# Expert tokens gathered six experts ahead into eight buffers, with the expert loops written out

## The edit

There are eight token buffers in place of four: the attention stage's `xn`, `qT`, `oT` and `x2T`, two each. Tokens are gathered six experts ahead, and meta nine ahead in place of six. `oT` and `x2T` become gather buffers, `yT` takes the place of `o_sb`, and the four projection matrices and `vblk` lie in one allocation. The reload of a W1 buffer waits for the hidden products that used it, that of a W2 buffer for the output products. The expert loops on SyncE, VectorE, ScalarE and TensorE are written out for all 48 experts instead of running as hardware loops over groups of eight.

```diff
 W = 8
-LOOPS = E // W
+XG = 8
-META = 6
-AHEAD = 3
+META = 9
+AHEAD = 6
+LEAD = 3
...
-        xg = [xn[:, 0, :], xn[:, 1, :]] + [qT[:, a].rearrange("p c t -> p (c t)") for a in range(2)]
+        xg = [xn[:, 0, :], xn[:, 1, :]] + [t[:, a].rearrange("p c t -> p (c t)") for t in (qT, oT, x2T) for a in range(2)]
+        yT = o_sb[:].rearrange("p a (c t) -> p a c t", c=S // 2)
...
-            with sp.Fori(1, LOOPS) as it:
-                for i in range(W):
-
-                    sp.wait_ge(s["y2_ps"], W * it + i - W + 1)
-                    load_weights(W * it + i, i)
+            for e in range(W, E):
+
+                sp.wait_ge(s["h_ps"], 2 * (e - W) + 2)
+                load_w1(e)
+                sp.wait_ge(s["y2_ps"], e - W + 1)
+                load_w2(e)
...
                 pool.wait_ge(meta_in[e % W], 16 * (e // W) + 16)
-                if e >= 4:
-                    pool.wait_ge(s["xg_ps"], e - 3)
-                pool.indirect_dma_start(xg[e % 4], None, normed,
+                if e >= XG:
+                    pool.wait_ge(s["xg_ps"], e - XG + 1)
+                pool.indirect_dma_start(xg[e % XG], None, normed,
...
-            for e in range(AHEAD):
+            for e in range(LEAD):
                 gather_meta(e)
             for e in range(AHEAD):
                 gather_tokens(e)
-            for e in range(AHEAD, META):
-                gather_meta(e)
+                if e + LEAD < META:
+                    gather_meta(e + LEAD)
             for e in range(E):
                 if e + AHEAD < E:
                     gather_tokens(e + AHEAD)
...
-            turn_tokens(0, 0, 0)
-            for i in range(W):
-                expert(0, i, False)
-            with pe.Fori(1, LOOPS - 1) as it:
-                for i in range(W):
-                    expert(it, i, False)
-            for i in range(W):
-                expert(LOOPS - 1, i, True)
-            output(E - 1, W - 1)
-            turn_back(E - 1, W - 1)
+            turn_tokens(0)
+            hidden(0, 0)
+            turn_tokens(1)
+            hidden(0, 1)
+            for e in range(1, E):
+                hidden(e, 0)
+                output(e - 1)
+                if e + 1 < E:
+                    turn_tokens(e + 1)
+                hidden(e, 1)
+                turn_back(e - 1)
+            output(E - 1)
+            turn_back(E - 1)
```

More of the change, by code:

```diff
@@ L150, in build @@
         meta_in = [ctx.enter_context(nc.semaphore(f"meta_in{i}")) for i in range(W)]
-        xg_in = [ctx.enter_context(nc.semaphore(f"xg_in{i}")) for i in range(4)]
+        xg_in = [ctx.enter_context(nc.semaphore(f"xg_in{i}")) for i in range(XG)]
         xall = sb("xall", [P, NT, D])
-        wq, wk, wv, wo = (sb(n, [P, KC, D]) for n in ("wq", "wk", "wv", "wo"))
+        proj = sb("proj", [P, 4 * KC * D + B * KC * NCH * 3 * DV])
+        wq, wk, wv, wo = (proj[:, i * KC * D:(i + 1) * KC * D].rearrange("p (k n) -> p k n", k=KC) for i in range(4))
         kblk = sb("kblk", [P, B * KC, FLAT])
-        vblk = sb("vblk", [CH, B, KC * NCH, 3 * DV])
+        vblk = proj[0:CH, 4 * KC * D:].rearrange("p (b q w) -> p b q w", b=B, q=KC * NCH)
         wrT = sb("wrT", [P, KC, E])
@@ L215, in build @@
         lval_by_step, lidx_by_step = (a[:].rearrange("p g (s w) -> p (g s) w", s=LT) for a in (lval, lidx))
-        w1 = [sb(f"w1_{i}", [P, S, KC, M]) for i in range(W)]
-        w2 = [sb(f"w2_{i}", [P, S, 2, KO]) for i in range(W)]
+        w1 = [sb(f"w1_{i}", [P, S, KC, M])[:] for i in range(W)]
+        w2 = [sb(f"w2_{i}", [P, S, 2, KO])[:] for i in range(W)]
         b2T = sb("b2T", [P, S // 2, E])
-        yT = sb("yT", [P, 2, S // 2, P])
         slot_of = sb("slot_of", [P, E], U32)
@@ L274, in load_x, with load_w1, load_w2 @@
                              ).then_inc(x_in[2 * b + u], 16)
-            def load_weights(e, i):
+            def load_w1(e):
                 for sl in range(S):
-                    sp.dma_start(w1[i][:, sl], W1[one(e, 1)][0][sl].rearrange("(p c) m -> p c m", c=KC)
-                                 ).then_inc(w_in[i], 16)
-                sp.dma_start(w2[i][:], W2[one(e, 1)][0].rearrange("s (p c) k -> p s c k", c=2)).then_inc(w_in[i], 16)
+                    sp.dma_start(w1[e % W][:, sl], W1[e][sl].rearrange("(p c) m -> p c m", c=KC)
+                                 ).then_inc(w_in[e % W], 16)
+            def load_w2(e):
+                sp.dma_start(w2[e % W], W2[e].rearrange("s (p c) k -> p s c k", c=2)).then_inc(w_in[e % W], 16)
             def store_normed(b, j, u):
@@ L291, in _ @@
                 else:
-                    sp.dma_start(dst[:], src.rearrange("(k p) n -> p k n", p=P)).then_inc(s[sem], 16)
+                    sp.dma_start(dst, src.rearrange("(k p) n -> p k n", p=P)).then_inc(s[sem], 16)
             load_x(0, 0)
@@ L295, in _ @@
                 load_x(i // 2, i % 2)
-            for i in range(W):
-                load_weights(i, i)
+            for e in range(W):
+                load_w1(e)
+                load_w2(e)
             with sp.Fori(0, B) as b:
@@ L421, in gather_tokens @@
                 pool.wait_ge(meta_in[e % W], 16 * (e // W) + 16)
-                if e >= 4:
-                    pool.wait_ge(s["xg_ps"], e - 3)
-                pool.indirect_dma_start(xg[e % 4], None, normed,
+                if e >= XG:
+                    pool.wait_ge(s["xg_ps"], e - XG + 1)
+                pool.indirect_dma_start(xg[e % XG], None, normed,
                                         bass.IndirectOffsetOnAxis(ap=meta[:, e, 0:1].bitcast(U32), axis=0)
-                                        ).then_inc(xg_in[e % 4], 16)
+                                        ).then_inc(xg_in[e % XG], 16)
             def scatter(e):
@@ L791, in _, with turned @@
             dve.tensor_copy(slot_of[:], bank[0][:, 0:E]).then_inc(s["slots_ready"], 1)
-            def turned(e, v):
+            def turned(e):
                 dve.wait_ge(s["xg_ps"], e + 1)
-                dve.tensor_copy(xgT[:, v, :, :], bank[2][:, D * v:D * v + D].rearrange("p (c t) -> p c t", c=KC)
-                                ).then_inc(s["xg_sb"], 1)
-            def biased(e, v):
+                dve.tensor_copy(xgT[:, e % 2, :, :], bank[2][:, D * (e % 2):D * (e % 2) + D]
+                                .rearrange("p (c t) -> p c t", c=KC)).then_inc(s["xg_sb"], 1)
@@ L802, in biased @@
+            def biased(e):
                 dve.wait_ge(s["y2_ps"], e + 1)
-                if past(e, 2):
+                if e >= 2:
                     dve.wait_ge(s["back_ps"], e - 1)
                 for c in range(S // 2):
-                    dve.tensor_scalar(yT[:, v, c, :], bank[3 - 2 * v][:, c * P:(c + 1) * P],
-                                      b2T[:, c:c + 1, one(e, 1)].rearrange("p c e -> p (c e)"), None, ALU.add
-                                      ).then_inc(s["yT_sb"], 1)
@@ L810, in weigh @@
-            def weigh(e, i):
+                    dve.tensor_scalar(yT[:, e % 2, c, :], bank[3 - 2 * (e % 2)][:, c * P:(c + 1) * P],
+                                      b2T[:, c, e:e + 1], None, ALU.add).then_inc(s["yT_sb"], 1)
+            def weigh(e):
                 dve.wait_ge(s["back_ps"], e + 1)
-                if past(e, 2):
+                if e >= 2:
                     dve.wait_ge(s["scattered"], 16 * (e - 1))
-                dve.tensor_scalar(yo[:, i % 2, :], bank[0][:, 0:D], meta[:, one(e, 1), 1:2].rearrange("p a w -> p (a w)"), None, ALU.mult
+                dve.tensor_scalar(yo[:, e % 2, :], bank[0][:, 0:D], meta[:, e, 1:2], None, ALU.mult
@@ L816, in weigh @@
                                   ).then_inc(s["yo_ready"], 1)
[L818 to L826, removed]
-            for i in range(W):
-                expert(0, i, False)
-            with dve.Fori(1, LOOPS - 1) as it:
-                for i in range(W):
-                    expert(it, i, False)
@@ L832, in _ @@
-            for i in range(W):
-                expert(LOOPS - 1, i, True)
-            biased(E - 1, (E - 1) % 2)
-            weigh(E - 1, W - 1)
+            turned(0)
+            turned(1)
+            for e in range(1, E):
+                biased(e - 1)
+                if e + 1 < E:
+                    turned(e + 1)
+                weigh(e - 1)
+            biased(E - 1)
+            weigh(E - 1)
         @block.scalar
@@ L942, in _ @@
             act.preload_act_table(ACT.Gelu)
-            def expert(it, i):
-                e = W * it + i
+            for e in range(E):
                 for m in range(NM):
                     act.wait_ge(s["h_ps"], 2 * e + m // 4 + 1)
-                    if m == 0 and past(e, 2):
+                    if m == 0 and e >= 2:
                         act.wait_ge(s["y2_ps"], e - 1)
-                    act.activation(hT[:, i % 2, m, :], h_psum[i % 2][:, m, :], ACT.Gelu,
-                                   bias=b1T[:].rearrange("p n c -> p (n c)")[:, one(NM * e + m, 1)]
```

(35 more changed lines are left out.)

## The program it belongs to

```python
x = x + tanh(g_xattn[0]) * xattn(layernorm(x), ctx_1024, ...)     # 16 heads, causal
xf = layernorm(x).reshape(4096, 256)
vals, idx = top_k((xf @ Wr.T).T, 128)                 # 48 experts, 128 tokens each
w = softmax(vals, axis=-1)
xg = xf[idx]
h = gelu(einsum('ecd,esdm->ecsm', xg, W1) + b1[:, None])          # 4 slices of 256
y = einsum('ecsm,esmk->ecsk', h, W2) + b2[:, None]
out = zeros_like(xf).at[idx.reshape(-1)].add((y.reshape(48, 128, 256) * w[..., None]).reshape(-1, 256))
x = x + tanh(g_ffn[0]) * out.reshape(4, 1024, 256)
```

## Where the time went without the edit

| what | value |
|---|---|
| median of three runs | 690.5 us |
| profiled execution, own time | 689.49 us |
| profiled execution, span | 687.8 us |
| TensorE busy | 570.9 us (83%) |
| VectorE busy | 396.4 us (58%) |
| GpSimd busy | 260.0 us (38%) |
| hidden matmuls (line 1162), mean of one | 285 ns |
| DMA share, 420 to 460 us | 0.93, at 260 GB/s |
| DMA share, 500 to 540 us | 0.94, at 266 GB/s |
| DMA share, 620 to 660 us | 0.60, at 146 GB/s |

### Profiler output for the unedited kernel

The page is one execution under the profiler, slowest core; times in us unless marked ns, Lnnn a source line. Parts: engine busy times, 40 slices in busy tenths (PEclk is TensorE's granted clock), DMA queues, the critical chain, the costliest instruction groups (busy, mean ns, idle before and its releaser), DMA issues. The chain is left out here.

```text
span 687.8 us, 16040 instructions
## 1 busy us (share of the span) xinstructions
PE 570.9 (83%) x4510; PEld 502.1 (73%) x4510; DVE 396.4 (58%) x1284; ACT 304.2 (44%) x879; POOL 260.0 (38%) x440
## 2 busy tenths in 40 slices
PE   4789999999999999985000798988999989899992
PEld 3568888888888888873000788887888888888991
DVE  3657679999999999999996122222122222222221
ACT  0346666666666666652002233433333333333440
POOL 3446611111111111112121465555565665656641
PEclk9789999999999999995555799999999999999997
DMA  8990000200020002000101299998899999999321
GB/s 238 361 355 13 17 17 18 78 16 15 15 76 15 15 15 76 15 17 28 57 0 46 62 245 265 267 270 237 233 255 261 248 262 264 270 268 252 77 40 22
DMA packets 79692, 91.17 MB, mean 133 GB/s; under 512 B 8453, under 2 KB 53158, under 8 KB 79654
## 3 DMA queue, kind: packets, MB, share of 16 engines
q1 hardware_dynamic: 67455, 76.88, 34.5%
q0 software_dynamic: 10752, 12.64, 11.2%
q10 hardware_dynamic: 1447, 1.18, 0.8%
HBM read 75.21 MB, written 15.47 MB: 132 GB/s over the span
## 5 line engine op out<-in xcount | busy, mean ns | idle before, releaser
L1162 PE MATMUL score_ps<-xT,w 128*128 128x128 f32 x1536 | 200.2, 285 | 0.5 <-DVE xT L797 0.5
L950 ACT ACTIVATE probT<-score_ps,b1T 128x128 f32<-128x128 f32 x384 | 109.9, 368 | 193.3 <-PE score_ps L1162 193.3
L1162 PEld LDWEIGHTS score_ps<-xT,w 128*128 128x128 f32 x1536 | 192.5, 200 | 1.1 <-DVE xT L797 0.9
L433 POOL DMA_INDIRECT out_dram<-x,meta x48 | 77.3, 1611 | 105.0 <-DVE x L815 93.2
L806 DVE TENSOR_SCALAR yT<-bank,b2T 128x128 f32<-128x128 f32 x96 | 29.2, 346 | 115.5 <-PE bank L1176 110.9
L1050 PE MATMUL score_ps<-kblk,qT 128*128 (+3 forms) x256 | 80.0, 452 | 2.5 <-DVE prob L604 1.3
L360 POOL TENSOR_SCALAR ln_var<-ln_mv 128x1 f32<-128x1 f32 x64 | 14.1, 220 | 173.0 <-DVE ln_mv L655 146.6
L1096 PE MATMUL score_ps<-vblk,probT 124*128 (+4 forms) x640 | 74.3, 272 | 0.0
L1096 PEld LDWEIGHTS score_ps<-vblk,probT 124*128 124x128 f32 (+1 forms) x640 | 74.0, 192 | 0.1
L815 DVE TENSOR_SCALAR x<-bank,meta 128x256 f32<-128x256 f32 x48 | 23.2, 484 | 85.8 <-PE bank L1186 82.2
L1050 PEld LDWEIGHTS score_ps<-kblk,qT 128*128 128x128 f32 x256 | 44.7, 197 | 26.5 <-issue 18.8
(11 more groups left out here) (166 smaller groups left out, 852.1 us busy)
## 6 DMA issues: line engine op xcount, KB each, us to landing
w<-in_L_ffn_W_dram SPq DMA_DIRECT2D x240, 256.0 KB, 4.2
xall<-in_x_dram SPq DMA_DIRECT2D x8, 512.0 KB, 10.0
normed<-x SPq DMA_DIRECT2D x32, 128.0 KB, 1.7
out_dram<-xall SPq DMA_DIRECT2D x8, 512.0 KB, 3.4
table<-prob ACTq DMA_DIRECT2D x2, 384.0 KB, 4.9
meta<-table,slot_of POOLq DMA_INDIRECT x48, 3.7
out_dram<-x,meta POOLq DMA_INDIRECT x48
xn<-normed,meta POOLq DMA_INDIRECT x24
```

Source lines behind the costliest of these rows:

```text
L433: pool.indirect_dma_start(out_rows, bass.IndirectOffsetOnAxis(ap=meta[:, e, 0:1].bitcast(U32), axis=0), yo[:, e % 2, :], None, compute_op= ...
L950: act.activation(hT[:, i % 2, m, :], h_psum[i % 2][:, m, :], ACT.Gelu, bias=b1T[:].rearrange("p n c -> p (n c)")[:, one(NM * e + m, 1)]).t ...
L1162: mm = pe.matmul(h_psum[v][:, m, :], w1[i][:, sl, k, c::2], xgT[:, v, k, :], start=(k == 0), stop=(k == KC - 1))
```

## Measured

New time over old: 1.0056, so slower.

Over 20 runs of each, the changed kernel takes a median of 691.77 us (687.4 to 698.21) against 687.45 us (683.84 to 692.65) before: a ratio of 1.0056, 95% interval 1.0035 to 1.0078. One execution of the changed kernel, the one of 698.21 us, was in a slower state of the chip and is left out of the ratio. The profiled execution took 691.11 us, its span is 689.3 us.

A forecast was written before the change was run, and what follows sets the result against it. Gather waits held TensorE; without them, serial scatters would bind just above TensorE's 5.45 us. Forty experts going from 6.1 to about 5.7 us would give 16 us, the start costing about nothing: likeliest 674 us, range 664 to 687.

The forecast's parts named there:

- A gather that lands late no longer holds TensorE: Expert stage: gathering tokens six experts ahead with eight buffers keeps late gathers from stopping TensorE, which waited 21.5 us.
- If every gather wait went, 21.5 us would be saved: Expert stage from 415 us: upper saving without gather waits; serial scatters leave about 16 us over forty experts.
- the scatter's landing: Serial scatters while weights load: quieter ones land in 4.3 to 4.9 us, giving mean steps of 5.6 to 5.7 us.
- The early W1 reload: Expert weight loads: W1's reload starts a few microseconds sooner, buys nothing by itself and makes the DMA queues fuller.
- The other side: Expert stage: fuller queues stretch scatters, giving about 725 us, or 690 us if milder, to 6.0 us; slower 0.06.
- two rows with steps of 5.96 and 7.00 us: Serial scatters before the change: landings of 5.16 and 6.20 us, the next scatter beginning 0.8 us later.
- Writing the loops out should matter little: Expert loops: little effect expected, since the unlooped last experts already step at 5.45 us.

## Looking back

### Why the prediction was wrong

**The main cause of the outcome.** The prediction was 674 us (664 to 687), and the kernel took 691.77. The change removed one limit, and a second one of nearly the same length took over: the serial scatters. In the changed kernel each scatter waits for the landing of the one before, and 30 of the 31 from 420 to 620 us start 0.80 us after it, with their data ready since 2.8 us or more. They land in a median of 5.7 us there, which makes a step of about 6.5 us against TensorE's own 5.45 us. TensorE then waits for VectorE, and VectorE for the scatters. With the changed kernel's scatters split into two chains of the same size and number, which may overlap, the time fell from 691.77 to 661.12 us.

**"A gather that lands late no longer holds TensorE."** Right: the 21.5 us of gather waits are gone. But in their place came 15.0 us of waits for VectorE, which itself waited 153.4 us for scatters to land.

**"If every gather wait went, 21.5 us would be saved", less a third for the scatters.** This step failed, and its failing term is the scatter's landing. I took 4.3 to 4.9 us, a step of 5.6 to 5.7, and so a gain of 16 us over forty experts that had stepped at 6.1. It was 5.7 us, a step of 6.5, longer than before. The landing depends on what else the DMA engines carry at that moment. With W1 not reloaded it was 3.9 us (DMA share 0.46), and the kernel, still with one chain, took 662.17 us. It was 4.3 us with gathers and reloads put back and only the loops written out, 5.7 us in the changed kernel, and about 6 us with two chains (share 1.00). The Trainium skill, "DMA: Bandwidth & Descriptors", section "Queues, rings and completion order", says that each DMA engine takes turns between the queues that have work for it; the 3.9 us without and 5.7 us with W1 loads agree, though no run here shows the turns themselves.

The queues were not fuller on the mean: from 420 to 620 us the DMA engines moved 257 GB/s before and 255 GB/s after. What changed is which transfer meets the weight loads. Counted from the start times of the packets in both traces, 420 to 600 us: in the kernel before, 181 GB/s of weights moved while a scatter was in flight and 244 GB/s while a gather was; in the changed kernel it was 215 and 188. The early W1 reload does not explain this alone (below), and why the loads came to lie on the scatters stays open.

**Why the time came out the same.** From the starts of the scatters between 420 and 620 us the step was 6.15 us before and 6.52 us after. When the loads end the changed kernel's chain catches up: from 616.48 us to the last scatter at 679.77 us, 13 steps take 4.87 us each. So the mean over all 48 experts is 6.00 us before and 6.03 us after.

**The other side was named.** The prediction said that a stretch of the scatter step to 6.0 us would give 690 us. It was 6.03 us and 691.77 us. The hit is in part luck: 6.0 us was the mean step of the kernel before too, so the sum says little more than that an unchanged step gives an unchanged time. The prediction had two rows with steps of 5.96 and 7.00 us and took them for the slow end. In the kernel before they were exceptions: only 3 of the 33 scatters from 420 to 620 us followed a landing so closely.

**The gathers were a limit of their own in the kernel before, and an echo in another.** GpSimd issues the gather of expert e + 3 behind the scatter of e - 1, in one queue, so a scatter that waits also delays the gathers behind it. With tokens three ahead and W1 reloaded early the gather waits were such an echo: one chain of scatters gave 21.9 us of them and 693.19 us; two chains gave 2.2 us and 664.67 us. In the kernel before, where W1 is reloaded later, the trace shows another picture. There 30 of the 33 scatters from 420 to 620 us started 0.28 us after VectorE had their data, and a median of 1.9 us after the landing before. The chain of waits goes through the gather there in many places. One round of it (start us, us, what):

```profile
548.21 5.43 DMA xn<-normed,meta
...
553.68 0.50 PE bank L1147 x2
554.19 1.88 PE score_ps L1162 x16
556.07 0.23 PE bank L1186 x2
...
556.55 0.49 DVE x L815
557.04 0.27 issue
557.31 0.02 POOL out_dram L433
...
559.24 0.99 POOL meta L415
560.23 0.31 issue
560.54 0.69 POOL qT L424
```

A gather lands, TensorE turns its tokens, multiplies, turns an earlier expert's result back, VectorE weighs it, GpSimd scatters it, and behind that scatter stands the gather of two experts later. Such a round takes 560.54 - 548.21 = 12.33 us for two experts, 6.2 us each: the step of the kernel before, without any wait for a scatter's landing. Six ahead does break this round. Two chains were not tried in the kernel before, so what they would give there stays open. Going from three to six ahead was worth about 664.67 - 661.12 = 3.6 us once the scatters could overlap, and 1.4 us (693.19 to 691.77) before.

**The early W1 reload** was said to buy nothing by itself and to fill the queues. With it taken out of the change the kernel took 690.96 us, ratio 1.0024 (0.9993 to 1.0055) to the kernel before. I had then suspected it of stretching the scatters by starting together with them. With tokens six ahead that is refuted: the scatters on the chain of waits landed in 5.53 us without and 5.49 us with it. With tokens three ahead the landing differed: a median of 5.2 us with the early reload, 4.3 us without, while the gathers went the other way, 3.7 to 4.2 us against 5.1 to 5.9 us. The time did not change (693.19 and 692.36 us): one limit stood in for the other.

**"Writing the loops out should matter little."** With only the loops written out and the buffers moved the kernel took 692.36 us, ratio 1.0044 (1.0024 to 1.0064) to the kernel before, and the whole change has 1.0056 (1.0035 to 1.0078). So half a per cent is lost without the two active parts. Which piece costs it (the loops, the moved buffers, the order of the first gathers) was not taken apart, and since that kernel is held by its gathers and the changed one by its scatters, it is not shown that both lose it in the same place.

**DMA throughput as the limit** is ruled out: the two chains moved 290 to 295 GB/s at a share of 1.00 to 1.01 with TensorE never idle, where the changed kernel moved 237 to 240 GB/s from 500 to 580 us.

### What to carry to other kernels

Before removing the wait that the bottleneck engine shows, look for a serial chain beside it, and price its step with the landing that it has when the heavy loads fall on it (here 5.7 us), not with the one seen while they fall on another transfer (4.3 us). Where two waits sit in one in-order queue, the one that shows may be the echo of the other. What each transfer started behind tells them apart: here the landing before it (0.80 us after) or its own data (0.28 us after). An experiment that lets the serial transfers overlap then shows what the chain costs. Here the gain lay in the order of the scatters, and splitting them into two destinations would still need the sum of both to be paid for.

### What the runs showed of the hardware

A scatter's instruction on GpSimd is no measure of the scatter: it took about 1.6 us in the traces before and after and in the experiments, while the landing went from 3.9 to 6 us. The Trainium skill, "Perfetto Trace Analysis", section "DMA Instruction — SWDGE (GPSIMD)", says that the reported end of such an instruction is the end of writing the descriptors and not of moving the data; the trace agrees.

A DMA share of 0.93 to 0.94, as before the change, was not a full machine: at 1.00 to 1.01, with two chains of scatters, the same engines moved 290 to 295 GB/s in place of 260 to 266.

The mean DMA share does not tell how long one transfer takes. With only the loops written out the scatters landed in 4.3 us and the share was 0.87 to 0.96 over the stages from 420 to 620 us; in the changed kernel they landed in 5.7 us at 0.88 to 0.99.

A wait of TensorE can cost more than its length. In the kernel with only the loops written out, TensorE idled 2.3 us for a gather, and the 16 hidden matmuls after it took 3.41 us instead of 2.05. The clock granted in the idle stretch and in the next 3.9 us (same columns by stage):

```profile
464.60:466.90 2.30, 0.00 (x1) 0.01 (x1) 0.61 (x2) 0.14 (x1) 1.73 (x2) 1.00 1.11 227
466.90:470.80 3.90, 3.90 (x20) 3.90 (x21) 0.42 (x1) 0.00 (x0) 0.00 (x0) 0.56 0.96 321
```

That is a mean of 0.56, near the lower of the two levels (1.2 of 2.4 GHz), after the engine had done nothing for 2.3 us. In the changed kernel a wait of 1.69 us that ended at 616.84 us was followed by 3.41 us for the 16 hidden matmuls too, at a granted clock of 0.59 from 617.0 to 620.5 us; a wait of 1.67 us that ended at 529.44 us was not (2.15 us).
